# Value matmuls of the global attention: behind the even scores instead of behind the even maxima

## The diff under test

In steps with a max step (`first`), the call of `values1` moves from between the even max step and the odd probs step to between the even probs step and the even max step. The order probs, max, values, probs, max becomes probs, values, max, probs, max. Kept where it was is the call in the second pair of steps of the sequences 1 to 3 (`new`), whose buffer is the first of its sequence. The steps without a max step keep their order.

```diff
                 if what == "probs":
                     first = 16 * b + i + LEAD < 16 * BATCH
-                    if first and i % 2 == 1 and (b or i > 1):
-                        values1(*divmod(8 * b + i // 2 - 1, 8))
+                    pair, new = 8 * b + i // 2 - 1, b > 0 and i // 2 == 1
+                    if first and new and i % 2 == 1:
+                        values1(*divmod(pair, 8))
                     n0 = l1_banks(what, b, i, (T["ex"], 16 * b + i + 1))
...
                     last.then_inc(T["f_mm"], 1)
-                    if not first and i % 2 == 1:
-                        values1(*divmod(8 * b + i // 2 - 1, 8))
+                    if pair >= 0 and (first and not new and i % 2 == 0 or not first and i % 2 == 1):
+                        values1(*divmod(pair, 8))
```

## The program it belongs to

```python
q = (xn @ Wq + bq).reshape(B, S, H, dk).transpose(0, 2, 1, 3)
k = (xn @ Wk + bk).reshape(B, S, H, dk).transpose(0, 2, 1, 3)
v = (xn @ Wv + bv).reshape(B, S, H, D).transpose(0, 2, 1, 3)
scores = jnp.einsum('bhsd,bhtd->bhst', q, k) / jnp.sqrt(jnp.asarray(dk, x.dtype))
p = jax.nn.softmax(scores, axis=-1)
att = jnp.einsum('bhst,bhtd->bhsd', p, v)
out = att.reshape(S, B, D, H).sum(axis=-1).reshape(B, S, D)
```

## Where the time went without the edit

| | |
|---|---|
| median of three runs | 674.67 us (673.51 to 675.54) |
| profiled execution, span | 674.0 us |
| TensorE busy (matmul) | 585.9 us, 87% |
| VectorE busy | 516.2 us, 77% |
| ScalarE busy | 368.2 us, 55% |
| GpSimd busy | 300.5 us, 45% |
| exponentials, L895 | 64, 1024 ns each |
| reductions to maxima, L1291 | 64, 1220 ns each |
| alternation of probs and max steps | from 464.3 us to about 544 us |

### Its profile

How to read it: one execution, slowest core, us unless ns; L and a number is a source line. 1 busy time by engine, 2 the same in 40 slices (tenths; PEclk the granted TensorE clock), 3 DMA queues, 4 the chain that set the end, 5 groups by cost and what they waited for, 6 DMA issues and landing times.

```text
span 674.0 us, 14407 instructions
## 1 busy us (share of the span) xinstructions
PE 585.9 (87%) x5382; PEld 341.8 (51%) x5382; DVE 516.2 (77%) x919; ACT 368.2 (55%) x586; POOL 300.5 (45%) x254
## 2 busy tenths in 40 slices
PE   3577887999999999999999888878999999878994
PEld 2235655656767657667566556433232334444441
DVE  6787988889788888887898745897777757566772
ACT  0235353567576675765665573414756577436772
POOL 3465464554545554555656433413200010442776
PEclk9979999999999999999999899987999999999998
DMA  8303010010101010101110034344792343115441
GB/s 273 77 16 120 17 34 9 18 33 10 33 17 26 18 25 18 27 15 24 27 26 18 17 94 110 77 71 93 200 232 103 130 156 109 68 36 115 59 53 9
DMA packets 33297, 44.03 MB, mean 65 GB/s; under 512 B 9248, under 2 KB 24652, under 8 KB 32460
## 3 DMA queue, kind: packets, MB, share of 16 engines
q1 hardware_dynamic: 29260, 40.99, 23.0%
q0 software_dynamic: 3968, 2.12, 2.5%
HBM read 27.54 MB, written 8.41 MB: 53 GB/s over the span
## 4 chain that ended last, share of the span: by engine, by line
PE 50%; DVE 25%; issue 12%; ACT 7%; POOL 3%; DMA 2%; POOLq 0%; another core or an unknown queue 0%; DVEq 0%; SPq 0%; ACTq 0%
PE ps L1601 5%; PE ps L1632 4%; PE ps L1823 3%; PE ps L1610 3%; DVE smx L1089 3%; PE ps L1737 3%; DVE ssum L1059 3%; DVE mneg L1291 2%; ACT region_r L895 2%; PE ps L1487 2%; PE ps L1554 2%; PE ps L1502 2%; PE ps L1721 2%; PE ps L1488 2%; PE ps L1573 2%
## 5 line engine op out<-in xcount | busy, mean ns | idle before, releaser
L659 POOL TENSOR_TENSOR rnorm<-ssum_c,neg_half 128x16 f32<-128x16 f32 x32 | 94.8, 2962 | 102.5 <-DVE ssum_c L1062 101.1
L667 POOL TENSOR_TENSOR region_r<-region_b,region_w 128x512 f32<-128x512 f32 x60 | 77.8, 1316 | 43.9 <-DVE region_b L1067 43.4
L1291 DVE TENSOR_REDUCE mneg<-ps 128x2 f32<-128x1024 f32 x64 | 77.2, 1220 | 18.7 <-PE ps L1721 17.6
L895 ACT ACTIVATE region_r<-ps 128x1024 f32<-128x1024 f32 x64 | 63.2, 1024 | 34.2 <-PE ps L1737 34.1
L788 ACT ACTIVATE region_w<-ps 128x1024 f32<-128x1024 f32 x32 | 32.8, 1026 | 53.3 <-PE ps L1488 51.9
L764 ACT ACT_TABLE_LOAD x39 | 50.0, 1283 | 1.4 <-PEq L1970 0.7
L1487 PE MATMUL ps<-region_w,hT 128*128 128x512 f32 x64 | 36.9, 660 | 15.1 <-DVE region_b L1067 14.2
L624 POOL TENSOR_TENSOR var_eps<-mv,eps 128x4 f32<-128x4 f32 x20 | 4.5, 223 | 100.6 <-DVE mv L1004 100.6
L751 POOL DMA_INDIRECT out<-region_r x24 | 37.7, 1571 | 24.4 <-DMA out<-xr 11.3
L1601 PE MATMUL ps<-region_w 128*114 128x512 f32 x96 | 47.2, 615 | 0.6 <-ACT region_w L805 0.6
L1067 DVE TENSOR_TENSOR region_b<-ps,rnorm 128x1024 f32<-128x1024 f32 x32 | 39.1, 1223 | 8.1 <-POOL rnorm L659 7.1
(11 more groups left out here) (287 smaller groups left out, 1413.5 us busy)
## 6 DMA issues: line engine op xcount, KB each, us to landing
region_w<-in_wx SPq DMA_DIRECT2D x16, 768.0 KB, 4.4
region_b<-region_w SPq DMA_DIRECT2D x56, 130.0 KB, 2.3
parts_dram<-region_b SPq DMA_DIRECT2D x6, 384.0 KB, 2.6
xs_dram<-region_w SPq DMA_DIRECT2D x1, 1548.0 KB, 7.6
region_w<-in_wqkv SPq DMA_DIRECT2D x2, 768.0 KB, 8.4
pts<-xs_dram SPq DMA_DIRECT2D x24, 64.0 KB
region_w<-parts_dram SPq DMA_DIRECT2D x3, 384.0 KB, 6.9
region_b<-parts_dram SPq DMA_DIRECT2D x3, 384.0 KB, 7.4
```

The costliest lines, as they stand in the source:

```text
L659: g.tensor_tensor(rnorm[:, :], ssum_c[n % 2][:, :], neg_half[:, :], ALU.pow).then_inc(S["rnormed"], 1)
L667: g.tensor_tensor(dst, src, tab, ALU.mult).then_inc(S["rot_bb"], 1)
L895: act_(dst, bank(l1_bank[what, b, i], of=2), ACT.Exp).then_inc(T["ex"], 1)
L1291: d.tensor_reduce(mneg[b % 2][:, 2 * i:2 * i + 2], bank(l1_bank[what, b, i], of=2) .rearrange("p (q t) -> p q t", q=2), AX.X, ALU.max, neg ...
```

## Timing with the edit

Run time went up by 0.61%.

| | kernel before | changed kernel |
|---|---|---|
| median | 674.67 us (673.51 to 675.82, 5 runs) | 678.95 us (677.53 to 680.36, 5 runs) |
| ratio, 95% interval | | 1.0061 (1.004 to 1.0082) |
| profiled execution, span | 674.0 us | 676.8 us (its own time 678.67 us) |
| matmul / VectorE / ScalarE busy | 585.9 / 516.2 / 368.2 us | 585.7 / 512.3 / 369.5 us |
| reductions to maxima, L1291 | 64, 1220 ns each | 64, 1217 ns each |

The changed kernel is 4.3 us slower, 0.6%, and the interval of the ratio stays above 1. TensorE's and the reductions' work is the same, and behind the last reduction nothing differs: what is lost is lost while probs and max steps alternate, and it is carried to the end.

The account below looks back on a forecast made before the run. No engine is full; a three-engine loop of 3.25 us per two steps sets the pace. A reduction loop of 3.54 us replaces it: 15 pairs times 0.29 is 4.4 us, trimmed to 4, giving 678.7 us, range 675.8 to 681.3.

Parts of the forecast that it names:

- the loop over the exponential: Alternating probs and max steps: odd probs, exponential, even max, value matmuls; 3.25 us per two steps, at best 0.1 us less after.
- a loop of its own: Value matmuls, even max matmuls, their reduction, next even probs matmuls on the same banks: 3.54 us, 0.29 more than 3.25.
- 0.12 us from the load of weights to the first matmul: Link in the reduction's loop, ahead of the even probs matmuls, counted as 0.12 us of the 3.54.
- the short wait of 0.22 us: Before the change, the next even probs step's wait for the even max reduction, read in one place as 0.22 us.
- The other terms: Rest of the 3.54 us loop: values 1.00, max matmuls 0.60, reduction 1.22, to load 0.05, probs matmuls 0.55 us.
- about 15 pairs: Of 42 steps, about 15 pairs follow each other in the new order; 15 times 0.29 is 4.4 us.
- a little is to be taken off for the first sequence: First sequence, with uneven periods partly held by other VectorE work: lowers the expected loss from 4.4 to 4 us.
- the delay carries to the end: Steps behind the alternation have TensorE on their path, so the expected 4 us delay should reach the kernel's end.
- The strongest rival: Reduction hides behind odd steps; some 17 pairs each save 0.1 us of hidden load, about 673.0 us; no separate chance given.

## Afterwards

### Why the prediction was right in its time, and where its sum was not

The forecast was 4.0 us slower, 678.7 us; measured were 4.3 us, 678.95 us, and 0.6% once more in a second set of runs (678.81 beside 674.97 us). The main cause is the one that it named. Two kinds of steps take turns on TensorE: a max step makes scores that VectorE reduces to row maxima, and a probs step makes them again for ScalarE's exponential. Every step takes the next of three pairs of PSUM banks, so an even probs step needs the banks of the even max step before it. The value matmuls (1.00 us) now stand ahead of the even max matmuls, which start 1.53 us behind the even probs step in place of 0.85 (510.48 after 508.95 us, before 508.85 after 508.00). The next even probs step must then wait for their reduction of 1.22 us, and TensorE stands idle for 0.45 us. What shows it: with these reductions halved (half of the keys left out, 0.69 us each) the new order took 675.48 us and the old order 675.91 us, so the loss of 4.3 us was gone.

Point by point, with a plain pair for two probs and two max steps that have no other work between them, and probs steps counted from 0 to 63:

- That the loop over the exponential (value, max and probs matmuls and the exponential, one behind the other) stays near 3.25 us, at best 0.1 us less: right. It can be seen only where the reduction is short: then the new order takes 3.15 us for two steps and the old one 3.25.
- That the wait for the reduction becomes a loop of its own: right. In the chain of waits of the changed kernel values, max matmuls, reduction and probs matmuls follow each other, without the exponential.
- That this loop takes 3.54 us, 0.29 more than 3.25: mis-sized. It takes 3.46 us, 0.21 more. The term that should not have been there is 0.12 us from the load of weights to the first matmul. At the place that it was read from, TensorE was still busy with the max matmuls; the short wait of 0.22 us that the forecast saw there was one of the load alone. Where it has waited 0.45 us, load and matmul begin 0.01 us apart. The other terms were 0.04 us too short together.
- That about 15 pairs follow each other in the new order, all at one price: this step failed. 18 calls moved, but only nine pairs are plain. In the traces with the same granted clock in the first steps (0.83), step 0 to 44 takes 82.56 us before and 87.07 after, 4.51 more. Eight plain pairs carry 0.20 us each, with the last such pair's 0.25 together 1.9 us. Steps 25 to 29, where a transposition of the maxima and four VectorE operations queue behind the late reduction, carry 1.1 us (6.90 against 7.98). Steps 7 to 13, with the projection of queries and keys of a later sequence and another such transposition, carry 1.7 us (12.28 against 13.94). The rest, with the first five steps, gives back 0.1 us. Too many plain pairs at too high a price stood in for places that were left out, and the two errors nearly cancel: that the time came out within 0.3 us is in this part luck.
- That such places cost more was tried both ways. With only the two calls at the transpositions put back, steps 5 to 44 took 1.63 us less than in the changed kernel, and the kernel was 0.25% above the one before in place of 0.6%; with only these two calls changed, steps 5 to 44 took 1.44 us more than before. That is 0.7 to 0.8 us for each call against 0.20 for a plain pair. The times of whole executions agree but are too spread to show it by themselves (intervals of the ratios 1.0003 to 1.0046 and 0.9998 to 1.0048).
- That a little is to be taken off for the first sequence, as it is partly held by other work of VectorE: wrong way round. Other work in the first sequence made the change dearer there, not cheaper (the 1.7 us of steps 7 to 13).
- That the delay carries to the end: right. From the last of these reductions to the end of the span it is 130.1 us in both kernels.
- The strongest rival, that the reduction hides behind the odd steps after all and the time is 673.0 us: it does not hide. From 464 us on, TensorE stood idle ahead of probs matmuls for a reduction 12 times, 5.5 us in all, against 3 times and 1.3 us before.

A comparison of the two profiled executions alone would have misled by 1 us. The changed kernel's first five steps took 11.24 us against 10.09, but they did so at a mean granted clock of 0.70 against 0.83; the same kernel profiled again at 0.83 took 10.27 us, and a kernel with the old order in these steps took 11.13 us at 0.69. About 1.0 us of the 1.15 is the clock. And the profiled spans differ by only 2.8 us, as this execution of the changed kernel came to its first reduction 1.8 us earlier (417.4 against 419.2 us) and took 0.9 us less from there to its first probs step (44.25 against 45.10 us), in stages that the change does not touch.

The 0.97 us between steps 7 and 11 (9.93 us in the changed kernel, 8.96 before) do not divide into one price for each cause. With the value matmuls at the projection put back behind it, the stretch took 9.57 us; with the reductions halved in the new order it took 9.88 us, though by these the first wait in it was nearly gone. Both the value matmuls and the wait for the reduction delay the projection, whose copies by ScalarE then keep probs step 10 waiting for 0.87 us. What the new order costs there with neither stays open.

### What to carry to other kernels

Where two kinds of steps take turns in a ring of banks, a step is tied to the reader of the step that had the banks before it. Work that moves ahead of a producer therefore delays a later consumer of its banks, even if it has no data in common with either. Write down both loops, each with every link, before such a move, and take a link only from a place where the engine had really waited. Here the exponential's loop got shorter by 0.10 us, and the loop over the reduction, at 3.46 us, took over. The Trainium skill, "Perfetto Trace Analysis", section "Optimization Strategy", says that the same gap repeating on the engine that should be saturated can mean that there is not enough SBUF or PSUM for the next tile; the 0.45 us ahead of the even probs steps are such a gap. With the reader of the banks shortened from 1.22 to 0.69 us, TensorE's idle time ahead of probs matmuls for reductions fell from 5.5 us (12 times) to 0.5 us (once). Then walk through the irregular steps one by one, as an extra small step in the ring changes who waits for whom; here nine plain pairs carried 1.9 us of 4.5, and the irregular places the rest.

### What the runs showed of the hardware

- Behind a wait of TensorE, the load of weights and the first matmul began together in both places that were read. After 0.45 us idle for a reduction they began at 508.94 and 508.95 us in the changed kernel, and after 0.25 us idle for an exponential both at 505.59 us in the kernel before. The 0.12 us between load and matmul at 504.63 and 504.75 us in the kernel before came from max matmuls that were still running.
- The stretch at 1.2 GHz around the first probs steps differed in length between executions: the mean clock of the same five steps was 0.83 in four of the profiled kernels and 0.69 or 0.70 in the other four, and in both orders. It came behind the stage from 419 to 464 us, in which TensorE stood idle ahead of max matmuls for reductions 5 times, 4.4 us in all, in the kernel before. The lower clock made these steps 1.0 us longer, a quarter of the effect that was to be measured.
